# Q, K and gate products as single fp32 matmuls in place of three f32r matmuls each

**Profile.** The page is one execution under the profiler, slowest core; times in us unless marked ns, Lnnn a source line. Parts: engine busy times, 40 slices in busy tenths (PEclk is TensorE's granted clock), DMA queues, the critical chain, the costliest instruction groups (busy, mean ns, idle before and its releaser), DMA issues.

```text
span 675.1 us, 16342 instructions
## 1 busy us (share of the span) xinstructions
PE 642.6 (95%) x4716; PEld 421.7 (62%) x4717; DVE 469.7 (70%) x1756; ACT 418.0 (62%) x1140; POOL 193.6 (29%) x317
## 2 busy tenths in 40 slices
PE   5999999998999999999999799999889999999996
PEld 3666777766675656565656376766656565656563
DVE  5474555547938887777777688888857676767675
ACT  3433443356547676767676576666666777776763
POOL 1044000057200057500000056666667690000000
PEclk9899999999889999999999799999999999999999
DMA  9991111115820001100000011111112100000001
GB/s 290 288 268 44 40 44 43 32 39 149 321 64 1 2 32 52 52 0 0 0 0 0 19 41 51 51 47 50 33 37 55 52 0 0 0 0 0 1 18 47
DMA packets 47873, 38.23 MB, mean 57 GB/s; under 512 B 4883, under 2 KB 41555, under 8 KB 47702
## 3 DMA queue, kind: packets, MB, share of 16 engines
q1 hardware_dynamic: 44326, 31.20, 15.4%
q0 software_dynamic: 3072, 6.30, 3.2%
q10 hardware_dynamic: 432, 0.20, 0.1%
HBM read 25.35 MB, written 12.33 MB: 56 GB/s over the span
## 4 chain that ended last, share of the span: by engine, by line
PE 70%; DVE 16%; issue 6%; ACT 5%; DVEq 1%; DMA 1%; POOL 1%; POOLq 0%; ACTq 0%
PE bank L415 11%; PE bank L400 11%; PE bank L452 10%; PE bank L352 7%; PE bank L373 5%; PE bank L477 5%; DVE sm L1051 4%; PE bank L733 3%; ACT sm L1003 3%; PE bank L720 3%; PE bank L718 2%; PE bank L747 2%; PE bank L748 2%; PE bank L757 2%; DVE hst L1029 2%
## 5 line engine op out<-in xcount | busy, mean ns | idle before, releaser
L563 ACT ACTIVATE pr<-sm,nmax 128x128 f32<-128x128 f32 (+3 forms) x272 | 149.9, 552 | 26.4 <-DVE nmax L624 24.7
L624 DVE CUSTOM_DVE_ANT_0 sm<-bank,maskw 128x128 f32<-128x128 f32 (+3 forms) x272 | 121.3, 488 | 14.5 <-issue 11.6
L644 DVE SCALAR_TENSOR_TENSOR resid<-bank,rinv,resid 128x128 f32<-128x128 f32 x264 | 74.1, 342 | 55.2 <-PE bank L477 48.4
L569 ACT ACTIVATE prT<-bank 128x512 f32<-128x512 f32 x100 | 58.3, 583 | 81.7 <-PE bank L415 81.6
L415 PE MATMUL bank<-ident,pr 128*128 128x128 f32 x680 | 97.6, 281 | 4.2 <-DVE prT L430 2.1
L415 PEld LDWEIGHTS bank<-ident,pr 128*128 128x128 f32 x680 | 74.6, 142 | 38.5 <-issue 19.3
L400 PE MATMUL bank<-kT,qT 64*64 64x128 f32 (+3 forms) x1024 | 91.9, 451 | 0.0
L452 PE MATMUL bank<-prT,vv 128*64 128x128 f32 (+3 forms) x512 | 76.0, 439 | 0.0
L733 PE MATMUL bank<-wreg,hT 128*128 x496 | 69.5, 283 | 3.4 <-DVE moe_rows L1061 2.8
L452 PEld LDWEIGHTS bank<-prT,vv 128*64 128x64 f32 x512 | 31.7, 136 | 55.0 <-issue 55.0
L733 PEld LDWEIGHTS bank<-wreg,hT 128*128 128x128 f32 x496 | 60.1, 191 | 8.4 <-issue 5.3
(11 more groups left out here) (200 smaller groups left out, 1077.7 us busy)
## 6 DMA issues: line engine op xcount, KB each, us to landing
moe_rows<-sorted SPq DMA_DIRECT2D x62, 64.0 KB, 1.8
made<-moe_rows SPq DMA_DIRECT2D x62, 64.0 KB, 1.6
sorted<-zeros SPq DMA_DIRECT2D x1, 2560.0 KB, 16.2
wreg<-in_L_ffn_W_dram SPq DMA_DIRECT2D x1, 2048.0 KB, 11.4
wreg<-in_L_ffn_b_dram SPq DMA_DIRECT2D x1, 2048.0 KB, 15.9
wreg<-in_L_ffn_w_gate_dram SPq DMA_DIRECT2D x1, 1792.0 KB, 8.9
wreg<-in_L_ffn_w_up_dram SPq DMA_DIRECT2D x1, 1792.0 KB, 13.2
wreg<-in_L_ffn_w_down_dram SPq DMA_DIRECT2D x7, 256.0 KB, 7.4
```

Source lines behind the costliest of these rows:

```text
L563: nc.scalar.activation(pr[:, par, h, q_off(qt):q_off(qt) + n], sm[:, qt % 2, h, 0:n], ACT.Exp, bias=nmax[:, par, c:c + 1], scale=-1.0, acc ...
L569: copy_turned(A, g, lambda d, s: nc.scalar.activation(d, s, ACT.Copy)).then_inc(A.tc[g], 1)
L624: nc.vector.tensor_tensor_reduce(sm[:, qt % 2, h, 0:n], scores_at(qt, h), maskw[:, T - n:T], A.scale, 3e38, ALU.add, ALU.min, nmax[:, par, ...
L644: ins = nc.vector.scalar_tensor_tensor(t, out_bank(A, h)[:, bass.ts(qt, P)], rinv[:, 2 * qt + h:2 * qt + h + 1], t, ALU.mult, ALU.add)
```

**Starting point.**

| what | value |
|---|---|
| median of 3 runs | 672.46 us (672.12 to 674.56) |
| profiled execution, its own time | 676.91 us |
| span of its trace | 675.1 us |
| granted TensorE clock, mean | 0.987 of full speed |
| busy: PE / VectorE / ScalarE / GpSimd | 642.6 / 469.7 / 418.0 / 193.6 us |
| chain of waits, share by engine | PE 70%, DVE 16%, issue 6%, ACT 5% |

**Reference program.**

```python
xn = _layernorm(x, axis=-1)
x = x + _L0_attn_ref(xn, ...) + _L0_ffn_ref(xn, ...)
xn = _layernorm(x, axis=-1)
x = x + _L1_attn_ref(xn, ...) + _L1_ffn_ref(xn, ...)

# in _L0_ffn_ref: x @ w_router picks one of the 7 routed experts per token, or the shared one alone
up = jnp.einsum('btd,edh->ebth', x, w_up)
gate = jax.nn.silu(jnp.einsum('btd,edh->ebth', x, w_gate))
exp_out = jnp.einsum('ebth,ehd->ebtd', up * gate, w_down)
# in _L1_attn_ref
q = jnp.einsum('ntc,hdc->nhtd', x_q, w_q)
k = jnp.einsum('ntc,hdc->nhtd', x_q, w_k)
v = jnp.einsum('ntc,hdc->nhtd', x_q, w_v)
a = jnp.einsum('nhtd,nhsd->nhts', q, k) / math.sqrt(q.shape[3])
```

**Change tried.** The Q and K projections of the second attention and the gate of the routed experts become one fp32 matmul each, from the fp32 operands that the kernel already had. The buffers of high and low parts go, with the ScalarE copies that made the high parts, the VectorE and GpSimd subtractions that made the low parts, and the semaphores between them. The copy that stages a pair's Q and K weights moves 256 columns and no longer 512.

```diff
-        wqk1 = sb("wqk1", [P, PAIRS, 2, 2, P], F32R)
+        wqk1 = sb("wqk1", [P, PAIRS, 2, P])
-        stage_qk = sb("stage_qk", [P, 2, 2, P], F32R)
+        stage_qk = sb("stage_qk", [P, 2, P])
-        xn_parts = sb("xn_parts", [P, 2, NTOK], F32R)
...
-                for k, (w, v) in enumerate(((0, xn_high), (1, xn_high), (0, xn_low))):
-                    mm = nc.tensor.matmul(bank[n][:, :], stage_qk[:, w, n, :], v[:, t], start=(k == 0), stop=(k == 2))
-                return mm
+                return nc.tensor.matmul(bank[n][:, :], stage_qk[:, n, :], xnT[:, t], start=True, stop=True)

             if A.H == 2 and isinstance(u, int) and u < B:
-                pe.wait_ge(s_xl, u + 1)
+                pe.wait_ge(L[1].xnT, u + 1)
...
-            pe.wait_ge(M0.xl, j + 1)
...
-            for n, (part, w) in enumerate(((0, gate_high), (0, gate_low), (1, gate_high))):
-                mm = nc.tensor.matmul(bank[2 + par][:, :], xs_parts[:, par, part, :], of_expert(w), start=(n == 0), stop=(n == 2))
-            mm.then_inc(M0.g, 1)
+            nc.tensor.matmul(bank[2 + par][:, :], xsT[:, par, :], of_expert(gate_w), start=True, stop=True).then_inc(M0.g, 1)
...
-        def act_gate_high(act, e):
...
-        def dve_gate_low(dve, e):
...
-                nc.scalar.activation(xs_parts[:, par, 0, :], src, ACT.Copy).then_inc(M0.xe, 1)
...
-                    nc.vector.tensor_tensor(xs_parts[:, s, 1, :], xsT[:, s, :], xs_parts[:, s, 0, :].bitcast(F32),
-                                            ALU.subtract).then_inc(M0.xl, 1)
...
-            if l == 1:
-                nc.scalar.activation(xn_high[:, b * T:(b + 1) * T], turn_bank(l, b)[:, :], ACT.Copy)
...
-                nc.gpsimd.tensor_tensor(xn_low[:, t], xnT[:, t], xn_high[:, t].bitcast(F32), ALU.subtract).then_inc(s_xl, 1)
...
-            def low_parts(a):
-                dve.wait_ge(s_wtc2, a + 1)
-                V.tensor_tensor(wqk1[:, a, 1, :, :].rearrange("p n c -> p (n c)"), pair_bank(a)[:, 0:2 * P],
-                                wqk1[:, a, 0, :, :].rearrange("p n c -> p (n c)").bitcast(F32), ALU.subtract).then_inc(s_wlow, 1)
...
-            dve.wait_ge(L[1].xnT, 1)
-            V.tensor_tensor(xn_low[:, 0:T], xnT[:, 0:T], xn_high[:, 0:T].bitcast(F32), ALU.subtract).then_inc(s_xl, 1)
```

More of the change, by code:

```diff
@@ L207, in two_layers @@
         s_we0 = sem("w0_experts")
-        s_gate_high = sem("gate_high_parts")
-        s_gate = sem("gate_parts")
         s_raw = sem("raw1_loaded")
@@ L231, in two_layers @@
         s_stage_wo = sem("pair_out_staged")
-        s_wlow = sem("pair_low_parts")
-        s_xl = sem("xn_low_parts")
         s_dve = sem("dve_step")
@@ L299, in __init__ @@
                     self.sg = sem("m0_silu")
-                    self.xl = sem("m0_rows_low_parts")
                 self.u = sem(f"m{n}_up")
@@ L571, in act_stage @@
         def act_stage(act, p):
-            for dst, src in ((stage_qk[:, :, :, :].rearrange("p w n c -> p (w n c)"),
-                              wqk1[:, bass.ds(p, 1), :, :, :].rearrange("p a w n c -> p (a w n c)")),
+            for dst, src in ((stage_qk[:, :, :].rearrange("p n c -> p (n c)"),
+                              wqk1[:, bass.ds(p, 1), :, :].rearrange("p a n c -> p (a n c)")),
                              (stage_v[:, :], wvp1[:, bass.ds(p, 1), :].rearrange("p a c -> p (a c)"))):
@@ L759, in pe_shared_down @@
             mm.then_inc(S0.dn, 1)
-        def act_gate_high(act, e):
-            act.wait_ge(s_wg0, 16)
-            nc.scalar.activation(gate_high[:, e, :], gate_w[:, e, :], ACT.Copy).then_inc(s_gate_high, 1)
-        def dve_gate_low(dve, e):
-            dve.wait_ge(s_gate_high, e + 1)
-            nc.vector.tensor_tensor(gate_low[:, e, :], gate_w[:, e, :], gate_high[:, e, :].bitcast(F32),
-                                    ALU.subtract).then_inc(s_gate, 1)
         def act_shared(act, v):
@@ L845, in moe0_pe @@
             pe.wait_ge(s_we0, 16 * (1 + ROUTED0))
-            pe.wait_ge(s_gate, ROUTED0)
+            pe.wait_ge(s_wg0, 16)
             run0(pe, step, -3, TILES0 + 1)
@@ L855, in rows @@
                 src = bank[6][:, 0:P]
-                nc.scalar.activation(xsT[:, par, :], src, ACT.Copy)
-                nc.scalar.activation(xs_parts[:, par, 0, :], src, ACT.Copy).then_inc(M0.xe, 1)
+                nc.scalar.activation(xsT[:, par, :], src, ACT.Copy).then_inc(M0.xe, 1)
             def silu(j, par):
@@ L882, in moe0_act @@
                 act_shared(act, v)
-                if 0 <= v - SPLIT < ROUTED0:
-                    act_gate_high(act, v - SPLIT)
                 if v in between:
@@ L891, in step @@
             def step(j, s, kind):
-                if in_range(j + 2, TILES0):
-                    dve.wait_ge(M0.xe, j + 3)
-                    nc.vector.tensor_tensor(xs_parts[:, s, 1, :], xsT[:, s, :], xs_parts[:, s, 0, :].bitcast(F32),
-                                            ALU.subtract).then_inc(M0.xl, 1)
                 if in_range(j, TILES0):
@@ L913, in moe0_dve @@
                     dve_shared_add(dve, v // HC - 1)
-                if 0 <= v - SPLIT < ROUTED0:
-                    dve_gate_low(dve, v - SPLIT)
                 if v in between:
@@ L1446, in _ @@
                 nc.gpsimd.tensor_tensor(resid[:, t, :], resid[:, t, :], xn[:, t, :], ALU.add).then_inc(s_mix0, 1)
-            for b in range(1, B):
-                t = slice(b * T, (b + 1) * T)
-                pool.wait_ge(L[1].xnT, b + 1)
-                nc.gpsimd.tensor_tensor(xn_low[:, t], xnT[:, t], xn_high[:, t].bitcast(F32), ALU.subtract).then_inc(s_xl, 1)
             pool.wait_ge(L[1].slots, 1)
@@ L1508, in turn_pairs @@
                     if a >= 2:
-                        pe.wait_ge(s_wlow, a - 1)
+                        pe.wait_ge(s_wtc2, a - 1)
                     for n in range(3):
@@ L1522, in fold @@
                 if qt == 0:
-                    pe.wait_ge(s_wlow, PAIRS)
+                    pe.wait_ge(s_wtc2, PAIRS)
                     pe.wait_ge(s_w2, 32)
@@ L1610, in _ @@
                     act.wait_ge(s_wt2, a + 1)
-                    nc.scalar.activation(wqk1[:, a, 0, :, :].rearrange("p n c -> p (n c)"), pair_bank(a)[:, 0:2 * P], ACT.Copy)
+                    nc.scalar.activation(wqk1[:, a, :, :].rearrange("p n c -> p (n c)"), pair_bank(a)[:, 0:2 * P], ACT.Copy)
                     nc.scalar.activation(wvp1[:, a, :], pair_bank(a)[:, 2 * P:3 * P], ACT.Copy).then_inc(s_wtc2, 1)
                 if b == 1:
-                    act.wait_ge(s_wlow, 1)
+                    act.wait_ge(s_wtc2, 1)
                     act_stage(act, 0)
@@ L1683, in first_inputs @@
                 dve_normalise(dve, 1, 0)
-                low_parts(PAIRS - 2)
-                low_parts(PAIRS - 1)
                 layer1_stats(2)
-            def low_parts(a):
-                dve.wait_ge(s_wtc2, a + 1)
-                V.tensor_tensor(wqk1[:, a, 1, :, :].rearrange("p n c -> p (n c)"), pair_bank(a)[:, 0:2 * P],
-                                wqk1[:, a, 0, :, :].rearrange("p n c -> p (n c)").bitcast(F32), ALU.subtract).then_inc(s_wlow, 1)
             for b in range(B):
                 dve_unit(dve, A0, b, b, lead=b < B - 1, while_values=first_inputs if b == B - 1 else None)
-                if b < B - 1:
-                    low_parts(2 * b)
-                    low_parts(2 * b + 1)
                 if b == 1:
@@ L1787 @@
 MIX_BEHIND = 3
-SPLIT = 5
 CLAMPED = "the table is a count of comparisons, clamped to the last expert by the instruction that writes it"
```

**Outcome.** The edit cost 1.8% of the run time.

The changed kernel takes 685.0 us (median of 4 runs, 683.66 to 688.05) against 672.29 us before (now also of 4 runs): a ratio of 1.0176, 95% interval 1.0150 to 1.0203, or +12.7 us by the medians. That is 1.0 us above the upper end of the predicted range.

A forecast was written before the change was run, and what follows sets the result against it. TensorE was taken to bound the kernel where the change acts. Q and K +6.7 us, gate +1.3 us and removed waits -1.5 us sum to +6.5 us, or 679.0 us, range 674.5 to 684.0 us.

The forecast's parts named there:

- TensorE bounds the second attention, and the chain there is PE alone: Middle of the second attention: only PE blocks form the chain of waits; Q and K projection takes 1.59 us per unit.
- Three f32r products together are cheaper than one fp32 product: Q and K of the second attention: three f32r products cost less than one fp32, about 0.21 us longer per unit.
- The fp32 pair stands in the first attention with 1.80 us, so each unit grows by 0.21 us: Second attention's Q and K block, priced from four first-attention fp32 records: 1.80 us against 1.59 us, about 0.21 us more.
- Times 32 units: Second attention: each of the 32 units gets about 0.21 us longer, +6.7 us in all.
- The gate costs +0.06 us a tile, +1.3 us: Routed expert stage: gate goes from 0.79 us to the up product's 0.85 us, for 22 tiles, +1.3 us.
- The side work that goes is worth 1.5 us at the opening: Second attention's opening: 0.7 us off the VectorE wait, the whole 0.60 us low-part wait, slightly earlier statistics: -1.5 us.

**Why the prediction was right in direction and wrong in size.**

The main cause of the slowdown is that three f32r products cost TensorE less than one fp32 product of the same shape, in stages that TensorE alone bounds. One f32r product of 512 columns is passed on after 0.233 us, so three take 0.70 us; one fp32 product takes 0.86 us. With only the products changed and all splitting work kept, the kernel took 686.58 us against 674.06 us (+12.5 us); the whole change took +12.7 us, where +6.5 us was forecast.

- *TensorE bounds the second attention, and the chain there is PE alone.* Right. Units grew from 11.20 to 11.53 us, as much as the Q and K block did (1.59 to 1.91 us), though every other engine had less to do.
- *Three f32r products together are cheaper than one fp32 product.* Right, and it decides the sign. The Trainium skill, FP8 and Floating Point Precision, section TensorE Precision Notes, says that true fp32 takes four passes through the array, the high and low halves in all pairings. The trace agrees in order, with 0.86 us against three times 0.233 us. The three products of the kernel before leave out low times low.
- *The fp32 pair stands in the first attention with 1.80 us, so each unit grows by 0.21 us.* This step failed. It took the price of a block from another stage, start to start, as if only the four records stood in it. Taken apart, the block before is six records of about 0.233 us and 0.19 us lost at its two ends; the new one is four records of 0.43 us and the same 0.19 us, 1.91 us. The block in the first attention has no such loss at its start, where full-array transposes stand ahead of it (0.43 us from its first record to the second, against 0.53 us), and its end is a wait for ScalarE's copy of Q (0.51 us behind the last record), so its 1.80 us did not hold the same ends. The growth is 0.32 us, half as much again. With V, which has weights of 128 rows, put right behind Q and K, the block came out at 1.82 us in the same place with the same operands: the difference lies in the neighbours, not in the products. The Trainium skill, TensorEngine Tiling (Array Packing), section Key Properties, says that "Changing tiling mode (not just tile) drains the TensorE". The traces agree: 0.10 us where weights of 64 columns come before, 0.08 to 0.09 us where weights of 64 rows follow. With V moved, both losses went with the neighbours: V's first record no longer lost 0.10 us, and its last one lost 0.09 us.
- *Times 32 units.* Also off, the other way: 25 of the 31 intervals grew. With Q and K alone in fp32 the kernel took 682.33 us against 674.06 us, +8.3 us (7.2 to 9.5 by the interval), where 25 x 0.325 gives 8.1 us and the prediction had +6.7 us.
- *The gate costs +0.06 us a tile, +1.3 us.* This step failed too, by the same mistake, and in us it is the larger miss: the 0.79 us between the starts of the gate and the up product held 0.08 us in which the transpose ahead was still running (the gate started 0.03 us behind it before and 0.11 us after), so the gate itself took 0.70 us. From tile to tile the growth is 0.16 us, 22 x 0.16 = 3.5 us. The kernel with Q, K and the gate changed took 4.2 us more than the kernel with Q and K alone changed.
- *The side work that goes is worth 1.5 us at the opening.* Near in the trace, open in the time. In two traces in which TensorE kept the full clock, the opening of the second attention took 8.51 us without the copies and subtractions and 9.67 us with them: 1.16 us less. The wait for the low part went whole, as forecast, and the wait for VectorE fell by 0.48 us, where 0.7 us was taken off. The timed runs do not settle it: against the kernel before, the first series gave +12.7 us without this work and +12.5 us with it, and on one chip the two kernels differ by 3.1 us in the median with overlapping intervals. So the total stays open between nothing and 3 us.

By the medians the miss of 12.7 - 6.5 = 6.2 us is made of 2.9 us at the gate (+4.2 us measured, +1.3 us forecast), 1.6 us at Q and K (+8.3 us, +6.7 us) and 1.7 us at the removed work (+0.2 us, -1.5 us), the last of them uncertain by about 3 us. With the terms read from the traces the sum is 8.1 + 3.5 - 1.2 = +10.4 us, inside the measured 10.1 to 13.6 us but at its lower end. The rest, 2.3 us, was not traced. Two profiles of the changed kernel differ by as much at the joints of the stages, where the granted clock varies: by 1.6 us at the opening and by 1.6 us in the second unit of the second attention.

**What to carry to other kernels.**

Price a block by the distance between its single records, and add its two ends separately: the start-to-start time of a block with other neighbours holds other ends, other waits and other overlaps. Where a stage is bounded by one engine, take the growth of the whole period (tile to tile, unit to unit) as the check on the sum. An emulation in several cheaper products can be faster than the one fp32 product that it replaces: here 0.70 us against 0.86 us. The work that it loads on other engines lay mostly beside TensorE; in the traces it showed where TensorE waited for it, at the opening of one stage, and in the time its price lies between nothing and 3 us.

**What the runs showed of the hardware that was not expected.**

The same program, after the same wait of 1.64 us, does not always get the same clock. In the first profile of the changed kernel the twenty records of value products at the opening took 4.10 us, at a granted clock of 0.55; run again they took 2.47 us at 1.00. The kernel with only the products changed did the same after a wait of 2.12 us: 2.47 us in one profile, 3.21 us in the other. In the second unit of the second attention, where 32 records of products with only 8 columns stand, the clock over the unit was 0.80 in the first profile of the changed kernel (17.01 us), 0.89 when it was run again (15.45 us) and 0.89 in the kernel before (15.08 us). The windows of the first profile of the changed kernel (us, PE busy with records, granted clock, DMA share, GB/s):

```profile
171.80:175.60 3.80, 3.80 (x20) 0.55 1.04 372
190.95:207.96 17.01, 17.01 (x114) 0.80 0.18 63
```

And of the same kernel run again:

```profile
171.00:173.20 2.20, 2.20 (x21) 1.00 1.03 363
```

The clock has two levels, 1.2 and 2.4 GHz, and a granted clock of 0.55 means that most of that stretch ran at the lower one. Differences of one or two us between two single profiles of this kernel at these joints are therefore not evidence for a change, unless the granted clock was the same in both.
